# Rotary arithmetic, row maxima and feed-forward routing regrouped among four engines of a transformer layer

**Profiler page.** One profiled execution on the slowest core, in us unless ns is written; L12 is line 12 of the kernel. 1 busy time (PEld: TensorE's weight loads), 2 busy tenths in 40 slices (PEclk: granted clock), 3 DMA queues, 4 the chain that ended last, 5 costly groups with the idle time before them and its releaser, 6 DMA issues. The chain is left out here.

```text
span 1196.6 us, 24456 instructions
## 1 busy us (share of the span) xinstructions
PE 835.6 (70%) x8008; PEld 656.8 (55%) x8008; DVE 786.1 (66%) x1853; ACT 634.0 (53%) x1898; POOL 446.2 (37%) x387
## 2 busy tenths in 40 slices
PE   2279898888788778877888888797878741675000
PEld 0268676666567666765676666675757530453000
DVE  4456557668775778686868687876887645653355
ACT  2157677666566666656665676576666620232011
POOL 1232224325532643273327233623462142100764
PEclk8579899889999989998999889998989875697555
DMA  7600000000000000000000000000000060796211
GB/s 260 218 1 1 10 2 19 10 1 30 32 10 2 12 19 10 2 9 19 10 2 8 18 10 3 22 2 1 3 21 1 2 173 2 226 316 180 62 35 41
DMA packets 56397, 53.97 MB, mean 45 GB/s; under 512 B 8126, under 2 KB 52734, under 8 KB 56256
## 3 DMA queue, kind: packets, MB, share of 16 engines
q1 hardware_dynamic: 42784, 41.94, 11.5%
q10 hardware_dynamic: 6848, 6.29, 1.7%
q0 software_dynamic: 6624, 3.98, 1.3%
HBM read 46.21 MB, written 20.10 MB: 55 GB/s over the span
## 5 line engine op out<-in xcount | busy, mean ns | idle before, releaser
L791 ACT ACTIVATE probs<-sc,neg_max 128x256 f32<-128x256 f32 x512 | 238.9, 496 | 62.9 <-DVE neg_max L921 62.6
L657 POOL TENSOR_TENSOR rope_a<-rope_a,rope_b 128x512 f32<-128x512 f32 x80 | 102.3, 1279 | 282.6 <-DVE rope_b L912 282.6
L916 DVE TENSOR_REDUCE row_max<-sc 128x2 f32<-128x512 f32 x256 | 175.1, 684 | 39.1 <-PE sc L1254 38.9
L1282 PE MATMUL tb<-probs_t,v 128*64 128x256 f32 x1024 | 154.7, 455 | 36.3 <-ACTq L786 30.4
L734 ACT ACTIVATE probs_t<-tb 128x512 f32<-128x512 f32 x256 | 139.5, 604 | 52.8 <-PE tb L1268 52.5
L1268 PE MATMUL tb<-ident,probs 128*128 128x128 f32 x1024 | 138.6, 278 | 4.6 <-DVE heads_t L945 2.5
L230 POOL TENSOR_TENSOR q_t<-rope_a,q_t 128x512 fp32r<-128x512 f32 x64 | 81.0, 1266 | 135.6 <-ACT q_t L762 135.6
L1282 PEld LDWEIGHTS tb<-probs_t,v 128*64 128x64 f32 x1024 | 81.5, 161 | 89.8 <-ACTq L786 37.0
L945 DVE TENSOR_TENSOR heads_t<-tb,sums_t 128x512 f32<-128x512 f32 x64 | 44.3, 692 | 127.9 <-PE tb L1282 104.3
L1304 PE MATMUL op<-wo,heads_t 128*128 128x256 f32 x512 | 121.2, 380 | 0.9 <-DVE heads_t L945 0.9
L1268 PEld LDWEIGHTS tb<-ident,probs 128*128 128x128 f32 x1024 | 113.1, 142 | 15.6 <-issue 7.7
(11 more groups left out here) (202 smaller groups left out, 1500.5 us busy)
## 6 DMA issues: line engine op xcount, KB each, us to landing
w_gate_up<-in_w_gate SPq DMA_DIRECT2D x16, 384.0 KB, 6.9
w_gate_up<-in_w_up SPq DMA_DIRECT2D x16, 384.0 KB, 9.8
w_down<-in_w_down SPq DMA_DIRECT2D x16, 384.0 KB, 9.4
w_raw<-in_wqkv ACTq DMA_DIRECT2D x12, 256.0 KB, 11.6
expert_rows_in<-zero SPq DMA_DIRECT2D x1, 3072.0 KB, 13.2
mod_b<-modulation SPq DMA_DIRECT2D x8, 384.0 KB, 3.5
rows<-expert_rows_in SPq DMA_DIRECT2D x16, 192.0 KB, 6.0
expert_rows_out<-out_rows ACTq DMA_DIRECT2D x32, 96.0 KB, 5.4
```

Source lines behind the costliest of these rows:

```text
L657: nc.gpsimd.tensor_tensor(rope_a[:, job.par], rope_a[:, job.par], rope_b[:, job.par], ALU.add).then_inc(roped, 1)
L791: nc.scalar.activation(probs[:, par, i, h], sc[h][:, i], ACT.Exp, bias=neg_max[:, par, i, h:h + 1], accum_out=row_sum[:, par, i, h:h + 1]) ...
L916: nc.vector.tensor_reduce(row_max[:, par, :, h], sc[h][:], AX.X, ALU.max).then_inc(row_max_done, 1)
L1282: last = nc.tensor.matmul(out[c * D:(c + 1) * D, m], v[:, g, j, h * D:(h + 1) * D], probs_t[:, h, j], start=(j == 0 and m == 0), stop=(j = ...
```

**Old kernel.**

| | before |
|---|---|
| time, median of three runs | 1193.63 us |
| profiled execution, its own time | 1198.7 us |
| its span | 1196.6 us |
| PE busy | 835.6 us (70%) |
| PE weight loads busy | 656.8 us (55%) |
| DVE busy | 786.1 us (66%) |
| ACT busy | 634.0 us (53%) |
| POOL busy | 446.2 us (37%) |
| PE busy in 60 to 500 us | 365.75 us of 440 |
| PE busy in 500 to 940 us | 362.03 us of 440 |
| DVE busy in 60 to 500 us, in 500 to 940 us | 303.34 us, 332.67 us |
| granted clock, both stretches | 0.93 |

**Computes.**

```python
for b in range(8):                                       # x[b] is 256 x 256
    h = layernorm(x[b]) * (1 + ca) + sa
    q = rope(h @ Wq + bq) * SCALE                        # 32 heads of 64
    k = rope(h @ Wk + bk) * SCALE; v = h @ Wv + bv       # 8 key-value heads
    #   rope: first = even * cos - odd * sin;  second = odd * cos + even * sin
    s = q @ k.T, masked where |i - j| > 128              # 4 query heads share a k
    p = softmax(concat(s, sink))[..., :-1]
    x[b] += ga * ((p @ v) @ Wo + bo)
    h2 = layernorm(x[b]) * (1 + cb) + sb
    score = sigmoid(h2 @ gate_w)                         # 64 experts in 8 groups
    # 4 best groups (sum of their 2 best), 6 best experts in them,
    # position of each token in its expert's queue, capacity 48
    y = sum over 6 of weight * expert(h2)
    shared = (silu(h2 @ ws_gate) * (h2 @ ws_up)) @ ws_down
    x[b] += gb * (y + shared)
```

**Change tried.** The bias and the rotary products are taken on VectorE straight from the PSUM bank, in four operations of 256 elements; `qk_raw` and ScalarE's copy to it are gone. VectorE adds the products too, instead of GpSimd. A q unit is treated in the step in which it is projected, behind the maxima; a second unit of kind K at the start of the next step, ahead of the maxima. The four score banks become one tensor; the maxima are taken for two heads at a time (two reductions of 1024 elements for four of 512); the negation and the sink argument are taken with a scalar operand for each head. The routing and norm chains are cut to pieces that stand between the rotary products and between the maxima; each piece waits for its forerunner when it begins rather than when it ends. ScalarE widens the inverse sums behind its first two heads' exponentials and copies the high part at the end of the step. The output bias times gate is added to x by GpSimd early in the round.

```diff
+            def rope_product(job, part):
+                if part == 0:
+                    dve.wait_ge(proj_done, job.pj + 1)
+                    if not isinstance(job.rope, int) or job.rope > 1:
+                        dve.wait_ge(lo_done, job.rope - 1)
+                e = part // 2
+                out, table = ((rope_a[:, job.par, e], k["cos"][:]), (rope_b[:, job.par, 1 - e], k["sin"][:, 1 - e]))[part % 2]
+                nc.vector.scalar_tensor_tensor(out, pj[:, e * S:(e + 1) * S], k["bias"][:, job.u, e:e + 1], table,
+                                               ALU.add, ALU.mult).then_inc(pj_read, 1)
+
+            def rope_add(job):
+                dve.wait_ge(pj_read, 4 * job.pj + 4)
+                nc.vector.tensor_tensor(rope_a[:, job.par], rope_a[:, job.par], rope_b[:, job.par], ALU.add).then_inc(roped, 1)
+
+            def row_maxima(n, par, pair):
                 dve.wait_ge(scores_done, n + 1)
-                nc.vector.tensor_reduce(row_max[:, par, :, h], sc[h][:], AX.X, ALU.max).then_inc(row_max_done, 1)
-
-            def negate_maximum(n, s, par, h):
-
-                dve.wait_ge(row_max_done, R * n + h + 1)
-                nc.vector.scalar_tensor_tensor(neg_max[:, par, :, h], row_max[:, par, :, h], -1.0,
-                                               k["neg_sink"][:, s, h:h + 1].to_broadcast((P, NT)), ALU.mult, ALU.min)\
-                    .then_inc(neg_max_done, 1)
...
+                heads = slice(2 * pair, 2 * pair + 2)
+                nc.vector.tensor_reduce(row_max[:, par, heads], sc[:, heads], AX.X, ALU.max).then_inc(row_max_done, 1)
+
+            def negate_maxima(n, s, par, pair):
+
+                dve.wait_ge(row_max_done, 2 * n + pair + 1)
+                for h in (2 * pair, 2 * pair + 1):
+                    nc.vector.tensor_scalar(neg_max[:, par, h], row_max[:, par, h], -1.0, k["neg_sink"][:, s, h:h + 1],
+                                            ALU.mult, ALU.min).then_inc(neg_max_done, 1)
...
             def step(section, tag, b, n, l):     # VectorE
...
-                if first:
-                    rope_products(first)
+                if second and second.kind == "K":
+                    for part in range(4):
+                        rope_product(second, part)
+                    rope_add(second)
+                for pair in range(2):
+                    if exists(n):
+                        row_maxima(n, par, pair)
+                    if ffn:
+                        ffn_maxima(b, l, pair)
+                    if exists(n):
+                        negate_maxima(n, s, par, pair)
+                        if pair == 1:
+                            sink_exponents(n, s, par, 0)
+                if ffn:
+                    ffn_maxima(b, l, 2)
                 if exists(n):
-                    for h in range(R):
-                        row_maximum(n, par, h)
-                        negate_maximum(n, s, par, h)
-                    sink_exponents(n, s, par)
-                if second and second.kind == "K":
-                    rope_products(second)
+                    sink_exponents(n, s, par, 1)
+                for part in range(4):
+                    if now:
+                        rope_product(now, part)
+                    if ffn:
+                        ffn_products(b, l, part)
+                if now:
+                    rope_add(now)
                 if l == 7:
                     attention_out(b)
-                if l is not None and section != "first":
-                    ffn_part(section, b, l)
+                if ffn:
+                    ffn_rest(section, b, l)
...
             def step(section, tag, b, n, l):     # ScalarE
...
-                if second and second.kind == "K":
-                    raw_out(second)
+                if ffn and l == 5:
+                    positions_out(section, b, b - 1)
                 if exists(n - 1):
-                    widen_inverse(n - 1, 1 - par)
                     for h in range(2):
                         turned_probs(section, f"P{h}{tag}", b, h)
                 if exists(n):
                     exps(n, par, 0)
-                if first:
-                    rope_hi(first, 1 - par)
-                if exists(n):
                     exps(n, par, 1)
                 if exists(n - 1):
+                    widen_inverse(n - 1, 1 - par)
                     for h in range(2, R):
                         turned_probs(section, f"P{h}{tag}", b, h)
+                if second and second.kind == "K":
+                    rope_hi(second, 1 - par)
                 if exists(n):
                     exps(n, par, 2)
                     exps(n, par, 3)
                     exp_sink(n, par)
                 if exists(n - 1):
                     sums_out(section, tag, b, n - 1)
-                if now:
-                    raw_out(now)
...
+                if now:
+                    rope_hi(now, par)
```

More of the change, by code:

```diff
@@ L169, in step_units @@
         names.append(f"PV{tag}")
+    if b is not None and b != 0 and tag == 4:
+        names.append("POS")
     return names
@@ L469, in attention @@
         attn = sb("attn", [P, NT, M])
+        bo_gated = sb("bo_gated", [P, 1, M])
         st2 = sb("st2", [P, NT, 6])
@@ L511, in attention @@
         tb = [psum(f"tb{i}", [P, 512]) for i in range(TURN_BANKS)]
-        sc = [psum(f"sc{i}", [P, NT, S]) for i in range(R)]
+        sc = psum("sc", [P, R, NT, S])
         op = psum("op", [P, NT, M])
@@ L586, in norm2_modulate, with add_bias_out @@
             eng.tensor_tensor(h2[:], h2[:], mod_b[:, 0:1].to_broadcast((P, NT, M)), ALU.add).then_inc(h2_done, 1)
+        def add_bias_out(eng, b):
+            if isinstance(b, int) and b == 0:
+                eng.wait_ge(late["ffn_in"], 16 * 5)
+            eng.wait_ge(gate_a_in, 16 * (b + 1))
+            eng.tensor_tensor(bo_gated[:], k["bo"][:].unsqueeze(1), gate_a[:], ALU.mult).then_inc(bo_step, 1)
+            wait_apart(eng, bo_step, 2 * b + 1)
+            xb = x[:, bass.ds(b * NT, NT)]
+            eng.tensor_tensor(xb, xb, bo_gated[:].to_broadcast((P, NT, M)), ALU.add).then_inc(bo_step, 1)
         def residual(eng, b):
[L590 to L593, removed]
+            wait_apart(eng, attn_read, b + 1)
+            wait_apart(eng, bo_step, 2 * b + 2)
             xb = x[:, bass.ds(b * NT, NT)]
@@ L686, in step @@
             def step(section, tag, b, n, l):
-                par = 1 - n_par(l, n)
+                par = n_par(l, n)
                 ffn = l is not None and section != "first"
                 first, second = jobs_before(section, b, n, l)
+                if first:
+                    rope_lo(first, 1 - par)
                 if ffn and l == 1:
@@ L693, in step @@
                     norm_modulate(b + 1)
-                if first:
-                    rope_add(first)
-                    rope_lo(first, par)
-                if second and second.kind == "K":
-                    rope_add(second)
-                if ffn and l == 3:
+                if ffn and l == 4:
                     shared_act(b - 1)
+                if l == 2:
+                    add_bias_out(pool, b)
                 if ffn and l == 6:
                     add_shared(pool, b - 1)
-                    scatter(b - 1, pairs[:6])
+                    scatter(b - 1, pairs[:3])
                 if ffn and l == 7:
-                    scatter(b - 1, pairs[6:])
+                    scatter(b - 1, pairs[6:9])
                 if second and second.kind == "K":
-                    rope_lo(second, par)
+                    rope_lo(second, 1 - par)
+                if ffn and l == 6:
+                    scatter(b - 1, pairs[3:6])
+                if ffn and l == 7:
+                    scatter(b - 1, pairs[9:])
                 if l == 7 and section != "last":
@@ L820, in step @@
                 nxt = l is not None and section != "last"
-                first, second = jobs_before(section, b, n, l)
+                _, second = jobs_before(section, b, n, l)
                 now, _ = jobs(section, b, n, l)
@@ L857, in step @@
                     copy_out(section, "HST", b, hs_t[:], S, F)
-                    positions_out(section, b, b - 1)
-                if second and second.kind == "K":
-                    rope_hi(second, 1 - par)
+                if now:
+                    rope_hi(now, par)
+                if nxt and l == 2:
+                    norm_scale(b + 1)
             def start():
@@ L931, in inverse_sums, with sink_exponents @@
+            def sink_exponents(n, s, par, pair):
+                dve.wait_ge(neg_max_done, R * n + 2 * pair + 2)
+                for h in (2 * pair, 2 * pair + 1):
+                    nc.vector.tensor_scalar(sink_arg[:, par, h], neg_max[:, par, h], k["sink"][:, s, h:h + 1], None,
+                                            ALU.add).then_inc(sink_arg_done, 1)
             def inverse_sums(n, par):
@@ L950, in attention_out @@
                 dve.wait_ge(op_done, HKV * (b + 1))
```

(145 more changed lines are left out.)

205 lines of the change are left out of this document (78 added, 127 removed).

**After the run.** New time over old: 0.9103, so faster.

The changed kernel took 1085.12 us, median of four runs (1081.51 to 1092.50), against 1193.97 us before on the same chip: a ratio of 0.9103 (95% interval 0.9051 to 0.9155), so 109 us less.

A forecast was written before the change was run, and what follows sets the result against it. The prediction took TensorE to bound attention, busy some 364 of each 440 us, with its idle time to be won. Gains of 31 + 28 + 8 less 19 made 48 us off: 1146 us, between 1108 and 1180.

The forecast's parts named there:

- the sum: TensorE's waits in attention: gains of 31, 28 and 8 us less charges of 19 us, 48 us off, giving 1146 us.
- The wait for the third turned head: TensorE's largest wait in attention, for ScalarE's copy of that head, 63.3 us; about half expected back, 31 us.
- less stretching: VectorE's q products, read from PSUM behind the maxima, should stretch less beside GpSimd, whose rotary work halves.
- The wait for the raw copy: TensorE's projection waiting for its bank, 31.0 us; VectorE frees it half a step ahead, so 28 us won.
- The wait behind the sums: TensorE's 29.0 us behind the sums' copy becomes a direct increment and ScalarE loses a copy: 8 us won.
- The charges of 19 us: Losses set against the gains: 16 us for maxima in pairs and 3 us for the widening ahead of the third copy.
- The pairs: Maxima in pairs bring the first exponential about 0.5 us later in 64 steps; perhaps half reaches TensorE, 16 us lost.
- The widening behind the first exponentials: On ScalarE, the widening of the inverse sums now stands ahead of the third head's copy: 3 us lost.
- The way to the other side: VectorE finishes steps late, holding the next maxima 0.4 us more than won in 64 steps: 1220 us; slower had chance 0.07.

**Why the prediction was wrong, and where it was right.**

The prediction was 1146 us (1108 to 1180) with a chance of 0.87 for faster, and the kernel took 1085.12 us. The direction was right. The gain was forecast as 48 us and was 109 us.

**The main cause of the outcome** is the rotary part. With it alone put back (copy by ScalarE, products from SBUF ahead of the maxima, addition by GpSimd) and all else of the change kept, the kernel took 1192.08 us against 1196.78 us before, and TensorE's idle time in attention was 143.7 us, against 77.7 us in the changed kernel and 154.8 us before. The rotary part's reading from PSUM and its place were each tried without the other, and each lost. Products from PSUM but in the next step took 1310.42 us; the clearest of their waits is for the projection bank that they hold (79 us of TensorE's). Products behind the maxima but from SBUF took 1260.76 us; their largest wait is for the low part of q, which comes late (47.8 us). As these runs are read, the direct read is what makes room to treat a q unit behind the maxima of the step in which it is projected. No run divides the gain between the two, and none puts the rotary part alone into the kernel before. It isn't the whole of what the gain needs either: with the feed-forward chains in one piece again 46 us of the gain were lost (1131.55 us), part of them by a later gate for the shared expert. The parts depend on each other: all of them but the rotary part together brought 0.3% (ratio 0.9968, 0.9934 to 1.0002).

**The step that failed: the sum counted idle time only, and too little of it.** It added up waits of TensorE, 48 us off, and put the busy time at no change, though the page before showed a granted clock of 0.93 in attention. Attention became 115 us shorter. TensorE's busy time for the same matmuls fell by 728.2 - 689.9 = 38 us as the clock rose to 0.98: a third of the 115 us that the sum doesn't have. The other 77 us are idle time, 29 us more than its 48. That shorter waits cause the higher clock is read from nine traces side by side and not from a run that changes one without the other.

**The wait for the third turned head (63.3 us) was taken as half won, 31 us.** It fell to 14.8 us, so 48 us came back. That is 17 us more than the term.

**Its reason was not rightly named.** The prediction took one step from the trace, in which the products took 5.3 us and delayed the first maximum, and hoped to win by less stretching. With the rotary part back the products had a mean of 755 and 683 ns in place of 929 and 918, the first maximum began 0.48 us behind the scores as in the changed kernel (1.18 us before), and the kernel was no faster than before, with 67.9 us of this wait. What was longer there than in the changed kernel, in the mean of 61 steps, is ScalarE's way through the first two heads' exponentials, 2.56 us in place of 1.84, because the q unit's high part (0.63 us) stands between them. The first two negations, on which GpSimd's addition can fall, took 0.20 us more. The prediction had no term for the high part, which the change moved to the end of the step. A single extreme step misled.

**The wait for the raw copy (31.0 us) was taken as nearly all won, 28 us.** It fell to 7.5 us, 23.5 us won. That was right to a few us.

**The wait behind the sums (29.0 us) was credited with 8 us.** It became 41.4 us. With the rotary part put back the direct increment stayed, and the wait was 30.7 us, so the increment shows no relief. The growth is probably that TensorE reaches this wait earlier when others vanish, while ScalarE's list still puts the copy of the sums behind all exponentials; no run shows it. The wait for the routing positions, 11.0 us before, is gone from the list after and wasn't in the sum.

**The charges of 19 us were wrong, and so was how they were divided.** The pairs were charged 16 us; with four maxima in place of two the kernel took 1086.41 us, no difference. The widening behind the first exponentials was charged 3 us, the right sign and far too little: with it put back ahead the kernel took 1063.12 us, 22 us less. Between the first and the last score step 13 us of it are shorter busy time at a clock of 1.00 and 6 us are less idle time; the wait for the third turned head fell from 14.8 to 3.0 us and others grew. So this part of the change works against it.

**The way to the other side** was a VectorE overloaded by addition and small operations, 1220 us. VectorE's busy time fell from 786.1 to 755.0 us, and the addition put back on GpSimd gave 1094.11 us, not a gain. It didn't happen.

**What to carry to other kernels.**

Where the stage's granted clock is under 1.00 and TensorE is the bound, a sum of the waits won can miss what the clock gives back: write down the stage's busy time at either clock as a second term (here 38 us beside 77 us). When an intermediate copy is taken away, ask what then frees the bank and when: the direct read pays only if it comes soon after the product, and a move in one engine's list that looks like the gain can lose by itself (69 us here). Take means over all steps before a chain is read from one. A change of several parts should be tried with each part left out, since one of them may cost (22 us here) while the whole wins.

**What the runs showed of the hardware that was not expected.**

TensorE did the same 7,290 matmuls of attention in 677.2 us in one kernel and 793.0 us in another, 17% more, with the order of its own list unchanged: the granted clocks were 1.00 and 0.85. The 16 matmuls of one product took 3.28 us after a wait of 1.79 us, and 1.95 us after one of 1.18 us elsewhere. A negation of two elements for each partition with two tensors from SBUF had a median of 164 ns and a mean of 410 ns before. As an operation with one tensor and a scalar operand its median was 224 ns and its mean 245 ns after, 260 ns with GpSimd's additions back at the end of the step, and 289 ns with the whole rotary part back. Sink arguments of the same form and size had means of 225 ns after and 489 ns with the rotary part back. The reading of 256 elements from PSUM with a scalar operand and a table from SBUF took 473 to 478 ns in all kernels that have it, whatever GpSimd did.
